# Queries ahead of values in the first stage, a reordered head of the first mixture, and mixture heads without dummy products

## The chip, the cores and the metric

The kernel runs on the 8 cores of one Trainium2 chip. Each core takes 4 of the 32 batch items; the cores exchange nothing. The metric is the device time in microseconds of the slowest core. The engines are TensorE (PE), VectorE (DVE), ScalarE (ACT), GpSimd (POOL), and SyncE (SP), whose queue issues most loads.

## The reference, cut to what matters

`x` is 32x128x128, the context `ctx` 32x120x128. Six blocks follow one another, each added to x: linear attention and a small feed-forward block, masked attention with one head and a mixture of 8 experts (two chosen), masked attention with 16 heads and a soft mixture of 16 experts, attention with 16 heads and a mixture of 8 experts (the nearest chosen). The change touches the first block and the starts of the three mixtures:

```python
# first block; _heads splits 128 into 16 heads of 8
q = softmax(_heads(layernorm(x) @ Wq.T + bq), axis=-1)
k = softmax(_heads(ctx @ Wk.T + bk), axis=-1)
v = _heads(ctx @ Wv.T + bv)
D_inv = 1.0 / sum(q * sum(k, axis=-2, keepdims=True), axis=-1, keepdims=True)
kv = einsum('bhnd,bhne->bhde', k, v)
out = q + einsum('bhnd,bhde->bhne', q, kv) * D_inv
x = x + out_as_rows @ Wp.T + bp
# first mixture, input xf = layernorm(x); xhat is xf normalised once more
w, idx = top_k(xf @ Wg, 2)
h = relu(einsum('end,edf->enf', xhat * gamma + beta, W1) + b1)
y = sum over the two chosen e, weighted by softmax(w), of (h @ W2 + b2 + xf)
```

## The kernel before, in words

Everything lives in SBUF; the work is written out by hand, one instruction list per engine, with semaphores between them. `PREP` (L111) names, for each engine, the order in which its preparing steps raise one shared semaphore, so `ready(name)` is a wait on a count. `after(name)` waits on a semaphore of the stage. `a1` is the first stage (both parts of the first block pair and the one-head attention), `m1`, `m2`, `m3` are the mixtures, `attention` is the second and third attention. On the chip 128 partitions hold tokens; the 4 batch items lie side by side in the free dimension.

First stage on TensorE (L1559 to L1593): 9 dummy products on ONE (L1562), two biases as products of one row (`biased`, L1551), keys from the context (`projected`, L1556), the value bias, values, the transposes of the normalised x (AN, L1501), two dummies (L1508), the queries (L1556), the sums and tiny products of the weight preparation, the flip of the queries, and the products of keys and values (L1591). VectorE takes the maximum of each head and subtracts it (`less`, L971, L972), sums, inverts and scales the keys (L983 to L985). ScalarE does the exponentials and copies out of PSUM (all copies are L570). After these products come the two divisions of VectorE (L1008), the scaling of queries on GpSimd (L458), their addition (L1020), the projection and the addition to x (L1042). GpSimd adds the projection's bias to x early (L423). L462, L463, L474 and L475 are GpSimd's two-input steps of the weight preparation.

Head of the first mixture: VectorE takes mean and spread; GpSimd computes two powers (L402, L404), then splits the values of the third and second attention in a high and a low half (L431, L433), prepares half of the weights (L482), and adds AN to X (L520). VectorE writes MH (L1212) and AN (L917). TensorE runs six dummies (L1513), transposes MH (L1501), four more dummies, and then, expert by expert, `up` in three products: high x high, low x high, high x low (L1937, L1938, L1941). ScalarE copies the high half (L570), VectorE subtracts for the low half (L1234). The gates are chosen on VectorE in 19 linked steps (L1251 to L1272), with one exponential on ScalarE (L763); they are transposed on TensorE in step (1, 3), copied, and used in step (2, 1), where (e, c) counts experts and quarters.

Heads of the second and third mixture: nine dummies (L1979, L2137), the transposes of MH, a copy on ScalarE (L773, L859), then the logits against the slots (L1988) and the loop of experts (`up`, L2106 to L2110). The third has three more dummies (L2140).

```python
def warm(k, n):
    for _ in range(n):
        mm(bank(k), SELX[:, SEL_QH, 0, :], SELX[:, SEL_QH, :, :], start=True, stop=True)
```

The queue of SP (L2168 to L2185) loads in this order: biases (one row), x, the first half of `early` (weights of keys and queries, identity), its second half, tiny, mid, rows, keep, and the large weights.

## Time and profile before

| | us |
|---|---|
| median of 3 runs | 317.51 (316.26 to 318.25) |
| the profiled execution | 316.28 |
| its span on the slowest core (core 7) | 314.5 |
| spans of the 8 cores | 311.2 to 314.5 |
| busy on the slowest core: PE, DVE, ACT, POOL | 274.6, 218.0, 178.4, 131.8 |

The execution's time is longer than its span by the launch around it. The profile is one execution; the busy time of an engine is no bound by itself, since the chain that ended last changes engines. The rows below are of core 7, where no other is named.

### The profile page before, as it was taken

To read this page: it belongs to the slowest core of one execution; us is meant where nothing else is said; L and a number is where in the kernel's file an instruction comes from. 1 tells how busy PE (TensorE), PEld (TensorE's weight loads), DVE (VectorE), ACT (ScalarE), POOL (GpSimd) and SP (SyncE) were. 2 spreads that over 40 slices of the span, in tenths; PEclk is the share of its full clock that TensorE was granted. 3 is DMA by queue.
4 is the path that set the end of the run, shared out by engine and by line. 5 is a ranking of instruction groups with operands and counts; after the bars stand their busy time and mean duration, and the time that the engine had idled before them with its cause. 6 is when DMAs were issued, how large, how long until landed. Compare 5 with 4: busy or idle time off the path is not lost.

```text
span 314.5 us, 6750 instructions; the slowest of 8 cores (311.2 to 314.5 us)
## 1 busy us (share of the span) xinstructions
PE 274.6 (87%) x2642; PEld 197.8 (63%) x2642; DVE 218.0 (69%) x566; ACT 178.4 (57%) x365; POOL 131.8 (42%) x144
## 2 busy tenths in 40 slices
PE   7988897779999997889787975999896898899992
PEld 2675495357888893456544764888793687466662
DVE  2266968977787676655648898678527665578995
ACT  2040447248798874568319955557743895245551
POOL 3203560699500001558045416565502492426552
PEclk9989999999999999999679999999999555599999
DMA  7994000330566620000000000000000000000000
GB/s 173 347 306 200 0 0 2 125 147 3 163 240 198 221 117 0 2 2 3 3 0 0 0 2 0 3 3 2 2 2 0 2 2 3 1 2 0 2 2 33
DMA packets 3880, 18.19 MB, mean 58 GB/s; under 512 B 856, under 2 KB 1409, under 8 KB 2441
## 3 DMA queue, kind: packets, MB, share of 16 engines
q1 hardware_dynamic: 3705, 17.52, 16.5%
q8 instruction: 21, 0.34, 0.4%
q10 hardware_dynamic: 144, 0.25, 0.3%
q14 instruction: 10, 0.08, 0.1%
HBM read 17.50 MB, written 0.26 MB: 56 GB/s over the span
## 4 chain that ended last, share of the span: by engine, by line
PE 63%; DVE 16%; ACT 14%; issue 4%; POOL 2%; DVEq 0%; ACTq 0%; POOLq 0%
PE PS L1950 7%; PE PS L1513 3%; PE PS L2043 3%; ACT MA L782 3%; DVE MA L1163 3%; PE PS L2110 2%; PE PS L2106 2%; PE PS L2107 2%; PE PS L1941 2%; PE PS L1517 2%; PE PS L1556 2%; PE PS L1937 2%; PE PS L1938 2%; PE PS L1551 2%; PE PS L1519 2%
## 5 line engine op out<-in xcount | busy, mean ns | idle before, releaser
L1950 PEld LDWEIGHTS PS<-W,MA 128*128 128x128 f32 x224 | 29.4, 192 | 4.0
L505 POOL TENSOR_TENSOR MA<-MA 120x1024 f16<-120x1024 f32 x12 | 26.2, 2187 | 12.5 <-ACT MA L720 12.4
L1950 PE MATMUL PS<-W,MA 128*128 128x128 f32 x224 | 29.5, 275 | 0.0
L745 ACT ACTIVATE MA<-PS,B1P 128x512 f32<-128x512 f32 x32 | 21.7, 679 | 8.5 <-PE PS L1941 5.1
L1163 DVE TENSOR_REDUCE MA<-PS 128x4 f32<-128x480 f32 x32 | 19.4, 652 | 10.1 <-PE PS L1803 10.1
L559 POOL TENSOR_TENSOR MA<-MA 128x512 f16<-128x512 f32 x16 | 18.5, 1158 | 16.5 <-ACT MA L868 16.5
L570 ACT ACTIVATE ANT<-PS 128x256 f32<-128x256 f32 (+2 forms) x18 | 6.8, 384 | 32.6 <-PE PS L1501 10.8
L493 POOL TENSOR_TENSOR ARS<-AVE,EXPO 128x2 f32<-128x2 f32 x4 | 3.2, 797 | 45.8 <-DVE AVE L947 45.8
L714 ACT ACTIVATE MA<-PS 120x1024 f32<-120x1024 f32 x16 | 16.4, 1025 | 4.8 <-PE PS L1837 3.7
L874 ACT ACTIVATE MA<-PS 128x512 f32<-128x512 f32 x16 | 9.6, 597 | 13.3 <-PE PS L2110 13.3
L546 POOL TENSOR_TENSOR MA<-MA 128x256 f16<-128x256 f32 x16 | 10.8, 698 | 13.2 <-ACT MA L842 13.2
L720 ACT ACTIVATE MA<-PS 120x1024 f16<-120x1024 f32 x16 | 16.3, 1019 | 0.0
L1513 PE MATMUL PS<-SELX 128*128 128x512 f16 x42 | 15.1, 498 | 0.7 <-ACT KE L613 0.7
L1383 DVE SCALAR_TENSOR_TENSOR MA<-PS,BUS,MA 128x256 f32<-128x256 f32 (+1 forms) x24 | 10.7, 479 | 6.6 <-ACT MA L835 6.6
L402 POOL TENSOR_TENSOR MF<-MF,EXPO 128x4 f32<-128x4 f32 x3 | 3.0, 1014 | 27.3 <-DVE AVE L911 27.3
L1941 PE MATMUL PS<-MHT,W 128*128 128x512 f16 x32 | 12.1, 379 | 2.3 <-DVE MHT L1234 2.3
L1470 DVE SCALAR_TENSOR_TENSOR MA<-MA,PS 128x512 f32<-128x512 f32 x16 | 10.9, 684 | 3.6 <-ACT MA L874 2.8
L1853 PE MATMUL PS<-VA,MA 120*128 120x9 f16 x128 | 11.8, 170 | 1.8 <-DVE AN L1155 1.7
L2132 PE MATMUL PS<-WB,MA 128*128 128x128 f16 x64 | 11.5, 219 | 1.9 <-DVE X L1462 1.9
L2043 PE MATMUL PS<-WD,MA 128*64 128x128 f16 x384 | 12.2, 220 | 0.9 <-POOL MA L546 0.9
L546 POOL TENSOR_TENSOR MA<-ANT,MA 128x256 f16<-128x256 f32 x16 | 10.8, 698 | 5.1 <-ACT MA L842 5.1
L1853 PEld LDWEIGHTS PS<-VA,MA 120*128 120x128 f16 x128 | 11.0, 104 | 2.8 <-DVE MA L1187 1.8
(385 smaller groups left out, 897.6 us busy)
## 6 DMA issues: line engine op xcount, KB each, us to landing
AA<-in_split SPq DMA_DIRECT2D x9, 1024.0 KB, 5.1
W<-in_w SPq DMA_DIRECT2D x2, 2048.0 KB, 16.3
MA<-in_mid SPq DMA_DIRECT2D x1, 704.0 KB, 14.9
...
```

The source lines that it names most:

```text
L505: pool.tensor_tensor(ETL[u % 3][0:S2], ET[u % 2][0:S2], ETH[u % 3][0:S2], ALU.subtract).then_inc(sem["at_etl"], 1)
L546: pool.tensor_tensor(dst[:, 1, :], HT[e % 2][:, j, :], dst[:, 0, :], ALU.subtract).then_inc(sem["m2_low"], 1)
L559: pool.tensor_tensor(HMS[n % 4][:, 1, :], HM[n % 2], HMS[n % 4][:, 0, :], ALU.subtract).then_inc(sem["m3_low"], 1)
L714: act.activation(ET[u % 2][0:S2].rearrange("p (a h) n -> p a (h n)", a=2), src, ACT.Exp, scale=float(HD) ** -0.5).then_inc(sem["at_exp"], 1)
L720: act.activation(ETH[u % 3][0:S2].rearrange("p (a h) n -> p a (h n)", a=2), src, ACT.Exp, scale=float(HD) ** -0.5).then_inc(sem["at_exp"], 1)
L745: act.activation(HID[:, c, :], bank(5 + (4 * e + c) % 3), ACT.Relu, scale=1.0 / WS, bias=B1P[:, 4 * e + c:4 * e + c + 1]).then_inc(sem["m1 ...
L1163: dve.tensor_reduce(MX[:, b, NK * j:NK * j + NK], bank(n % 2 + (6 if (b, r) == (0, 1) else 0), 0, NK * S2).rearrange("p (h k) -> p h k", h ...
L1513: mm(bank(k), SELX[:, SEL_QH, 0, :], SELX[:, SEL_QH, :, :], start=True, stop=True)
L1853: mm(bank(7, at, at + HD + 1), ETH[u % 3][0:S2, i, :], va[:, b, h, 0:HD + 1], start=True, stop=False)
L1941: mm(bank(5 + n % 3), high, flat[:, T:2 * T], start=False, stop=True).then_inc(sem["m1_up_ps"], 1)
L1950: last = mm(bank((4, 0)[(e - 1) % 2], N * b, N * b + N), HID[:, c, N * b:N * b + N], W2[:, e - 1, c, :], start=(c == 0 and b == 0), stop=( ...
L2043: last = mm(dst[SL2 * a:SL2 * a + SL2, D * b:D * b + D], HTS[e % 4][:, c, h, SL2 * b:SL2 * b + SL2], WDS[:, e, F2 * w + D * c:F2 * w + D * ...
```

## The change

It does these things:

- First stage: VectorE instead of GpSimd fills ONE, and FIRST (zero, with one row of ones). 19 dummies instead of 9 stand in front. The keys come without a bias; VectorE adds it in a pass of its own. The query bias is a product of 128 rows with FIRST. Then come the transposes of AN, three dummies on ONE instead of two others, the queries, and last the values, whose bias GpSimd adds after ScalarE's copy. GpSimd's addition of the projection bias to x stands behind the scaling of the queries. The biases are loaded for 128 partitions, behind x and `early`. The masks and three small tiles move on VectorE from ahead of the feed-forward squares to behind B1P.
- Head of the first mixture: no dummies; GpSimd's addition of AN to X, the weights, SEL2 and the slot steps stand ahead of the splits, and wait for the low half of MHT. The exponential of the gates moves from step (1, 0) to (1, 2), their transposes from (1, 3) to (2, 2), their use from (2, 1) to (3, 0). V32 lies elsewhere, so ScalarE's first step does not wait for the splits.
- Heads of the second and third mixture: no dummies.

```diff
-        BIA = WFC[0:1, 0:3 * D].rearrange("p (k d) -> p k d", k=3)
+        BIA = WFC[:, 0:3 * D].rearrange("p (k d) -> p k d", k=3)
+        FIRST = aa(2624, 128)
...
-        V32 = ma(4480, NB * D, NB, D)
+        V32 = ma(512, NB * D, NB, D)
...
-            pool.memset(ONE[:, :], 1.0)
...
-            pool.wait_ge(loaded["rows"], 32)
             pool.wait_ge(sem["a1_xn"], NB)
-            pool.tensor_tensor(X[:, :, :], X[:, :, :], BC[:, BP0, :].unsqueeze(1).to_broadcast([128, NB, D]),
-                               ALU.add).then_inc(sem["a1_xb"], 1)
...
+            pool.wait_ge(loaded["bias"], 16)
+            pool.wait_ge(sem["a1_copied"], 1)
+            pool.tensor_tensor(VV[0:S2, :, 0:D], VV[0:S2, :, 0:D], BIA[0:S2, 1, :].unsqueeze(1).to_broadcast([S2, NB, D]),
+                               ALU.add).then_inc(by("vv"), 1)
...
+            pool.wait_ge(loaded["rows"], 32)
+            pool.tensor_tensor(X[:, :, :], X[:, :, :], BC[:, BP0, :].unsqueeze(1).to_broadcast([128, NB, D]),
+                               ALU.add).then_inc(sem["a1_xb"], 1)
...
+                pool.wait_ge(sem["m1_xlo"], v("m1_xlo", 1))
+                pool.wait_ge(sem["my_xn"], v("my_xn", NB))
+                pool.tensor_tensor(X[:, :, :], X[:, :, :], AN[:, :, :], ALU.add).then_inc(sem["m1_xx"], 1)
+                pool.wait_ge(*ready("w1l", 1))
+                gain(1)
...
                 pool.wait_ge(*ready("v3"))
                 split("a3", V32[0:S2])
                 pool.wait_ge(loaded["c"], 16)
                 split("a2", C[:, :, :])
-
-                pool.wait_ge(*ready("w1l", 1))
-                gain(1)
-                for s in range(M1N):
...
-                        pool.tensor_tensor(X[:, :, :], X[:, :, :], AN[:, :, :], ALU.add).then_inc(sem["m1_xx"], 1)
...
-                            if s == 11:
-                                act.wait_ge(*ready("va3", 2))
...
-                        if (e, c) == (1, 0):
...
-                        if (e, c) == (1, 3):
+                        if (e, c) == (2, 2):
...
+                dve.memset(ONE[:, :], 1.0).then_inc(by("one"), 1)
+                step(dve.memset(FIRST, 0.0))
+                dve.memset(FIRST[0:1, :], 1.0).then_inc(by("first"), 1)
...
-                less(bank4(3, 128, S2), kq, 64)
+                dve.wait_ge(loaded["bias"], 16)
+                step(dve.tensor_tensor(kq, bank4(3, 128, S2), BIA[0:S2, 0, :].unsqueeze(1).to_broadcast([S2, NB, D]), ALU.add))
+                less(kq, kq, 64)
...
-                dve.wait_ge(loaded["mask"], 32)
-                dve.tensor_scalar(MB1[:, :], MKI[:, 0, :], 0.0, -BIG, ALU.is_equal, ALU.mult)
...
+                dve.wait_ge(loaded["mask"], 32)
+                dve.tensor_scalar(MB1[:, :], MKI[:, 0, :], 0.0, -BIG, ALU.is_equal, ALU.mult)
...
-                for _ in range(9):
-                    mm(bank(6, 0, 2 * N), table[:, 0:N], table, start=True, stop=True)
-                pe.wait_ge(loaded["bias"], 16)
-                biased(3, S2, 0)
-                biased(2, 128, 2)
+
...
+                ones(19)
                 pe.wait_ge(loaded["ct"], 16)
                 pe.wait_ge(loaded["early"], 16)
                 inc(projected(3, S2, CT, "wk0"), "kv_ps")
-                biased(0, S2, 1)
+                pe.wait_ge(loaded["bias"], 16)
+                pe.wait_ge(*ready("first"))
+                mm(bank(2), FIRST, BIA[:, 2, :].unsqueeze(1).to_broadcast([128, NB, D]), start=True, stop=False)
+                inc(turned(1, AN, "a1_xn", 1), "xn_ps")
+                ones(3)
+                after("xnt", 1)
+                inc(projected(2, 128, ANT, "wq0", begun=True), "q_ps")
                 pe.wait_ge(loaded["early2"], 16)
                 inc(projected(0, S2, CT, "wv0"), "kv_ps")
-                inc(turned(1, AN, "a1_xn", 1), "xn_ps")
-                warm_up(6, 2)
-                after("xnt", 1)
-                inc(projected(2, 128, ANT, "wq0"), "q_ps")
...
-                after("copied", 1)
+                pe.wait_ge(*ready("vv"))
+                pe.wait_ge(*ready("ones"))
...
-                        warm(5, 6)
                         turned(1, MH, "mn_xh", v("mn_xh", 1)).then_inc(sem["mn_xh_ps"], 1)
-                        warm(5, 4)
...
-                        if (e, c) == (1, 3):
...
-                        if (e, c) == (2, 1):
+                        if (e, c) == (3, 0):
...
-                warm(5, 9)
                 turned(0, MH, "mn_xh", v("mn_xh", 1)).then_inc(sem["mn_xh_ps"], 1)
...
-                warm(5, 9)
                 turned(1, MH, "mn_xh", v("mn_xh", 1)).then_inc(sem["mn_xh_ps"], 1)
                 pe.wait_ge(*ready("cents", 1))
-                warm(6, 3)
                 after("xpt", 2)
...
-            sp.dma_start(BIA.rearrange("p k d -> p (k d)"), t["rows"][0:1, BIASES:BDOWN]).then_inc(loaded["bias"], 16)
             load("x", X[:, :, :])
             sp.dma_start(EAR[:, 0:EARLY_A], t["early"][:, 0:EARLY_A]).then_inc(loaded["early"], 16)
+            sp.dma_start(BIA.rearrange("p k d -> p (k d)"), t["rows"][:, BIASES:BDOWN]).then_inc(loaded["bias"], 16)
             sp.dma_start(EAR[:, EARLY_A:N_EARLY], t["early"][:, EARLY_A:N_EARLY]).then_inc(loaded["early2"], 16)
```

How the lists change, in the rows of the program order. First TensorE at the start, before:

```order
L1562 MATMUL PS<-ONE 128x256 x9
L1551 MATMUL PS<-WFC,ONE 120x512
L1551 MATMUL PS<-WFC,ONE 128x512
L1556 MATMUL PS<-EAR,CT 120x128 x4
L1551 MATMUL PS<-WFC,ONE 120x512
L1556 MATMUL PS<-EAR,CT 120x128 x4
L1501 MATMUL PS<-EAR,AN 128x128 x4
L1508 MATMUL PS<-EAR 128x384 x2
L1556 MATMUL PS<-EAR,ANT 128x128 x4
L1578 MATMUL PS<-SET,ONE 128x512
L1581 MATMUL PS<-MA 16x128
L1582 MATMUL PS<-MA 8x8
```

and in the changed kernel (L1560 is `projected`, L1508 the transposes, L1569 the dummies on ONE):

```order
L1569 MATMUL PS<-ONE 128x256 x19
L1560 MATMUL PS<-EAR,CT 120x128 x4
L1577 MATMUL PS<-WFC,AA 128x512
L1508 MATMUL PS<-EAR,AN 128x128 x4
L1569 MATMUL PS<-ONE 128x256 x3
L1560 MATMUL PS<-EAR,ANT 128x128 x4
L1560 MATMUL PS<-EAR,CT 120x128 x4
L1586 MATMUL PS<-SET,ONE 128x512
L1589 MATMUL PS<-MA 16x128
L1590 MATMUL PS<-MA 8x8
L1591 MATMUL PS<-MA 128x128
L1501 MATMUL PS<-EAR,AA 128x128 x4
```

The queries (out of EAR and ANT) moved ahead of the values (the second EAR, CT), and the three one-row products became one of 128 rows (L1577).

GpSimd in the first stage, before (L423 adds the bias to X, L458 scales the queries):

```order
L404 TENSOR_TENSOR ARS<-AVE,EXPO 128x4
L419 COPY AA<-EAR 128x4x16
L423 TENSOR_TENSOR X<-X,ROW 128x512
L438 TENSOR_TENSOR MA<-CT,MA 128x480
L450 MEMSET AA 128x256
L452 COPY AA<-KEP 128x4 x2
L458 TENSOR_TENSOR AA<-AA 128x256 x2
L462 TENSOR_TENSOR AA<-SET,AA 128x512
L463 TENSOR_TENSOR AA<-AA,MH 128x512
```

and in the changed kernel (L438 is the values' bias, L459 scales the queries, L463 adds the bias to X):

```order
L405 TENSOR_TENSOR ARS<-AVE,EXPO 128x4
L419 COPY AA<-EAR 128x4x16
L434 TENSOR_TENSOR MA<-CT,MA 128x480
L438 TENSOR_TENSOR AA<-AA,WFC 120x4x128
L451 MEMSET AA 128x256
L453 COPY AA<-KEP 128x4 x2
L459 TENSOR_TENSOR AA<-AA 128x256 x2
L463 TENSOR_TENSOR X<-X,ROW 128x512
L467 TENSOR_TENSOR AA<-SET,AA 128x512
L468 TENSOR_TENSOR AA<-AA,MH 128x512
```

The addition to X went from ahead of the first stage's scaling to right behind it.

GpSimd in the first mixture, before (CAST and the TENSOR_TENSOR behind it are the splits into VA):

```order
L402 TENSOR_TENSOR MF<-MF,EXPO 128x4
L404 TENSOR_TENSOR ARS<-AVE,EXPO 128x4
L431 CAST VA<-MA 120x64x8
L433 TENSOR_TENSOR VA<-MA,VA 120x64x8
L431 CAST VA<-C 120x64x8
L433 TENSOR_TENSOR VA<-C,VA 120x64x8
L482 TENSOR_SCALAR MA<-W,KEP 128x512 x4
L520 TENSOR_TENSOR X<-X,AN 128x512
L522 TENSOR_TENSOR WFC<-EAR 32x1024
L524 TENSOR_TENSOR AA<-AA,EXPO 128x8
L527 TENSOR_SCALAR MA<-MA,AA 128x128 x8
```

and in the changed kernel:

```order
L403 TENSOR_TENSOR MF<-MF,EXPO 128x4
L405 TENSOR_TENSOR ARS<-AVE,EXPO 128x4
L517 TENSOR_TENSOR X<-X,AN 128x512
L487 TENSOR_SCALAR MA<-W,KEP 128x512 x4
L521 TENSOR_TENSOR WFC<-EAR 32x1024
L523 TENSOR_TENSOR AA<-AA,EXPO 128x8
L526 TENSOR_SCALAR MA<-MA,AA 128x128 x8
L427 CAST VA<-MA 120x64x8
L429 TENSOR_TENSOR VA<-MA,VA 120x64x8
L427 CAST VA<-C 120x64x8
L429 TENSOR_TENSOR VA<-C,VA 120x64x8
```

The splits went from first to last, and the addition of AN to X from behind the weights to the front.

## Rows read from the trace of the kernel before

**Rows 1.** The page: its span line and the granted clock in 40 slices.
```profile
span 314.5 us, 6750 instructions; the slowest of 8 cores (311.2 to 314.5 us)
...
PEclk9989999999999999999679999999999555599999
```

**Rows 2.** Timeline, core 7: start us, us, engine, line, tiles [idle before].
```profile
2.30 2.10 PE L1562 MATMUL PS<-ONE 128*128 128x256 bf16 x9 [2.30 <-POOL AA L412]
...
4.33 3.76 PE L1551 MATMUL PS<-WFC,ONE 1*120 1x512 f32 x4
...
7.60 1.11 DVE L917 TENSOR_SCALAR AN<-X,AMV,ARS 128x128 f32<-128x128 f32 x4 [1.22 <-POOL ARS L404]
...
8.03 2.06 PE L1556 MATMUL PS<-EAR,CT 128*120 128x128 f32 x8
...
13.86 1.06 PE L1501 MATMUL PS<-EAR,AN 128*128 128x128 f32 x4
...
15.61 2.07 PE L1556 MATMUL PS<-EAR,ANT 128*128 128x128 f32 x8
...
17.72 0.69 DVE L971 TENSOR_REDUCE AA<-PS 128x64 f32<-128x512 f32 x1 [6.18 <-PE PS L1556]
...
21.18 1.73 PE L1591 MATMUL PS<-AA 120*128 120x129 f32 x8 [0.67 <-ACT AQT L570]
...
25.43 0.56 DVE L1008 RECIPROCAL AA<-PS 128x64 f32<-128x64 f32 x1 [1.94 <-PE PS L1604]
...
46.18 1.03 PE L1683 MATMUL PS<-KEP,CT 128*120 128x128 f32 x8
```

**Rows 3.** Timeline, core 1, the products of keys and values, the first division.
```profile
20.27 1.13 PE L1591 MATMUL PS<-AA 120*128 120x129 f32 x8 [0.66 <-ACT AQT L570]
...
22.88 0.56 DVE L1008 RECIPROCAL AA<-PS 128x64 f32<-128x64 f32 x1 [0.82 <-PE PS L1604]
```

**Rows 4.** Timeline, core 7, VectorE and GpSimd in the first stage.
```profile
28.50 0.42 DVE L1020 TENSOR_TENSOR AA<-AA 128x256 f32<-128x256 f32 x1 [0.29 <-POOL AA L458]
...
37.59 1.32 POOL L474 TENSOR_TENSOR AA<-SET,AA 128x512 f32<-128x512 f32 x1 [2.58 <-DVE AA L1002]
37.69 1.24 DVE L1078 TENSOR_SCALAR SGB<-KEP,ROW 128x2 f32<-128x2 f32 x1
```

**Rows 5.** Timeline, core 7, head of the first mixture.
```profile
59.49 0.69 POOL L431 CAST VA<-MA 120x512 f16<-120x512 f32 x1
...
59.63 3.73 DVE L917 TENSOR_SCALAR AN<-X,AMV,ARS 128x128 f32<-128x128 f32 x4
59.77 0.60 PE L1501 MATMUL PS<-EAR,MH 128*128 128x128 f32 x4
...
60.40 0.60 ACT L570 ACTIVATE MHT<-PS 128x512 f16<-128x512 f32 x1 [2.00 <-PE PS L1501]
...
63.28 0.68 DVE L1234 TENSOR_TENSOR MHT<-PS,MHT 128x512 f16<-128x512 f32 x1
...
64.01 0.39 PE L1941 MATMUL PS<-MHT,W 128*128 128x512 f16 x1 [2.28 <-DVE MHT L1234]
```

**Rows 6.** Core 7, heads of the second and third mixture: timeline, chain, one window.
```profile
162.19 3.67 PE L1988 MATMUL PS<-MHT,SET 128*128 128x512 f32 x8 [0.96 <-ACT MHT L773]
...
167.58 1.51 ACT MA L782 x8
...
268.79 4.05 PE L1513 MATMUL PS<-SELX 128*128 128x512 f16 x9
...
271.40 1.12 DVE L1212 TENSOR_SCALAR MH<-X,AMV,MF 128x128 f32<-128x128 f32 x4 [1.06 <-POOL MF L402]
...
272.63 1.06 PE L1501 MATMUL PS<-EAR,MH 128*128 128x128 f32 x4
...
275.05 0.39 PE L2106 MATMUL PS<-MA,WA 128*128 128x512 f16 x1 [0.43 <-ACT MA L860]
...
273.00:276.00 3.00, 2.45 (x10) 0.95 (x9) 1.24 (x4) 1.84 (x3) 1.26 (x1) 0.81 0.00 0
```

More of the change, by code:

```diff
@@ L111 @@
 PREP = dict(
-    pool=("ones", "ind", "k2l", "betas", "fcw", "wpj", "w1g", "va3", "va3", "va2", "va2", "w1g", "sel2", "slot_rs", "slot_xn"),
+    pool=("ones", "ind", "k2l", "vv", "betas", "fcw", "wpj", "w1g", "w1g", "sel2", "slot_rs", "slot_xn", "va3", "va3", "va2", "va2"),
     scalar=("k2h", "abs", "abs", "fbv", "a8x", "betar", "ke2", "ke2", "k3h", "a1w", "o2", "w1h", "ke2", "ke2", "ke3", "ke3", "ke3", "ke3",
             "w1h") + ("wh",) * PIECES + ("set", "set"),
-    vector=("scales", "compared", "scales", "bdv", "bda", "wfc", "compared", "masks", "sgb",
-            "cents", "k3l", "b1p", "consts", "w1l", "v3", "slot_stats", "slot_aggr", "slot_mv", "w1l", "bdx") + ("wl",) * PIECES,
+    vector=("one", "first", "scales", "compared", "scales", "bdv", "bda", "wfc", "compared", "cents", "k3l", "b1p", "masks", "sgb",
+            "consts", "w1l", "v3", "slot_stats", "slot_aggr", "slot_mv", "w1l", "bdx") + ("wl",) * PIECES,
     tensor=("sums_ps", "tiny_ps", "sums_ps", "bda_ps", "low_ps", "betar_ps", "ke2_ps", "ke2_ps", "k3_ps", "a1w_ps", "o2_ps", "beta_ps",
@@ L509, in m1 @@
                 rstd(v, "mn")
+                pool.wait_ge(sem["m1_xlo"], v("m1_xlo", 1))
[3 more added lines that the diff above has]
+                gain(1)
+                own = (IDN[0:2 * E2, E2 * i:E2 * i + E2].unsqueeze(2).to_broadcast([2 * E2, E2, SL2]) for i in range(2))
+                pool.tensor_tensor(SEL2.rearrange("p k (a n) -> p (k a) n", a=2), *own, ALU.add).then_inc(by("sel2"), 1)
+                pool.wait_ge(*ready("slot_mv"))
+                pool.tensor_tensor(SRS, SRS, EXPO[:, :], ALU.pow).then_inc(by("slot_rs"), 1)
+                pool.wait_ge(*ready("slot_rs"))
+                for k in range(8):
+                    last = pool.tensor_scalar(SE[:, k, :], SE[:, k, :], SMV[:, k, 0:1], SRS[:, k:k + 1], ALU.subtract, ALU.mult)
+                last.then_inc(by("slot_xn"), 1)
                 pool.wait_ge(*ready("v3"))
@@ L1104, in a1 @@
                 last.then_inc(by("consts"), 1)
+                dve.wait_ge(*ready("masks"))
                 for h in range(2):
@@ L1548, in keys, with projected, ones @@
                     mm(dst, SELX[:, SEL_KL, k, :], KHL[stage][:, 1, :], start=False, stop=True).then_inc(by(f"ke{stage[1]}_ps"), 1)
-                def biased(k, rows, bias):
-                    mm(bank(k, 0, 512, rows), ONE[0:1, 0:rows], BIA[:, bias, :].unsqueeze(1).to_broadcast([1, NB, D]), start=True, stop=False)
-                def projected(k, rows, source, w):
+                def projected(k, rows, source, w, begun=False):
                     for b in range(NB):
-                        last = mm(bank(k, D * b, D * b + D, rows), source[:, b, :], early(w), start=False, stop=(b == NB - 1))
+                        last = mm(bank(k, D * b, D * b + D, rows), source[:, b, :], early(w), start=not begun, stop=(b == NB - 1) or not begun)
                     return last
-                pe.wait_ge(*ready("ones"))
+                pe.wait_ge(*ready("one"))
                 table = ONE[:, :].bitcast(BF16)
-                for _ in range(9):
-                    mm(bank(6, 0, 2 * N), table[:, 0:N], table, start=True, stop=True)
-                pe.wait_ge(loaded["bias"], 16)
-                biased(3, S2, 0)
-                biased(2, 128, 2)
+                def ones(n):
+                    for _ in range(n):
+                        mm(bank(6, 0, 2 * N), table[:, 0:N], table, start=True, stop=True)
+                ones(19)
                 pe.wait_ge(loaded["ct"], 16)
@@ L1961, in m1 @@
                                     last.then_inc(sem["m1_dn_ps"], 1)
-                        if (e, c) == (1, 3):
+                        if (e, c) == (2, 2):
                             after("top", 19)
```

17 lines of the change are left out of this document (4 added, 13 removed).

## The prediction

> **What bounds the kernel now.** I read the page first. Its span line gives 314.5 us on the slowest core and 311.2 us on the fastest, so the cores differ by 3.3 us, and the clock line shows where TensorE is held at 1.2 GHz for long (the four 5s, through the third attention) [rows 1]. The execution took 316.28 us, 1.8 us around the span; the median of the three timed runs is 317.51, which is 1.2 us above it. I make the sum against this execution and add the 1.2 us at the end. Then I read the timeline of core 7 at each place that the change touches, and of core 1 to see what a fast core does otherwise.
>
> In the first stage the reader is to see one chain on TensorE: two products of one row with the biases, keys, the value bias, values, then the transposes of the normalised x, and only then the queries [rows 2]. AN is complete at 8.71 (7.60 plus 1.11), but its transposes start at 13.86 and the query product ends at 17.68; VectorE sits idle for 6.18 us until then. The page's clock line says 9 tenths here, but durations say otherwise: eight 128x128 f32 passes take 2.06 to 2.07 us at 8.03 and at 15.61, and the same eight take 1.03 us at 46.18 [rows 2]. That is the ratio of 1.2 to 2.4 GHz: every product up to the queries' ran at the low level, although TensorE had hardly been idle since 2.30. Core 1 shows the price later on: its K-V products take 1.13 us instead of 1.73, and its first division comes 2.61 us after their start, on core 7 4.25 us [rows 2, 3].
>
> In the head of the first mixture TensorE waits 2.28 us for VectorE's low half of MHT [rows 5]. The four AN instructions in front of it take 3.73 us; the same four took 1.11 us at 7.60 [rows 2, 5]. GpSimd splits the value tensors in exactly that time (from 59.49). In the heads of the second and third mixture nine dummies run before the transposes: 4.05 us in the third, ending 272.84, while MH is complete at 272.52 [rows 6]. There the dummies are slightly late for the work and yet what TensorE has done when its clock comes back.
>
> **First stage.** The dummies start when VectorE has filled ONE. GpSimd's release came at 2.30; with ONE first on an idle VectorE I take 1.1. Nineteen at 0.23 us (2.10 over 9) end at 5.5. The keys need `early`, whose landing no row shows: it was there at 8.03, when TensorE came to it, and is now issued one place sooner; I take 6, between the dummies' end and that bound. So keys end at 8.0 at the low clock. Behind them: the query bias as a full 128-row product, 0.92 us at the high clock (3.67 over 4, [rows 6]) or 1.9 at the low (3.76 over 2, [rows 2]); four transposes, 0.60 or 1.06 [rows 2, 5]; the copy ANT, 0.60 [rows 5] and 0.1 of latency; queries, 1.03 or 2.07. At the high clock they end at 11.2, at the low one at 13.7, against 17.68. From there to the K-V products it was 3.5 us (17.68 to 21.18: two VectorE passes, three more, one wait). With the high clock that gives 14.7, and 15.1 because TensorE's queued sums, tiny products and flip stand in front; values (1.03), their copy (0.6) and GpSimd's new bias add (1.3, as the two-input 128x512 one at 37.59, [rows 4]) give 14.2, so they are just covered. With the low clock the values' branch becomes the late one (13.7+2.1+0.7+1.3 = 17.8) and the queued products, behind ScalarE's absolute values, bring it to about 20. The K-V start moves by 6.1 or by 1.2 us. Then core 1's 2.61 us replaces core 7's 4.25: another 1.6 us. VectorE's added bias pass for the keys (0.69, like the reduce at 17.72) lies beside TensorE's query work; uncovered it costs 0.7. The bias load grows from one row to 128 and moves behind `early`; 192 KB sit ahead of `early2`, whose user, the values, now has 10 us: nothing, or up to 1 us if it lands late.
>
> The move of X plus bias on GpSimd costs something: it now runs right behind the second query scaling, just when VectorE wants to add OO and QK, both in SBUF (L1020, 0.42 us at 28.50). Rows 4 show what that does: the tiny SGB instruction, two columns, lasts 1.24 us and ends at 38.93 with GpSimd's L474 (38.91). So L1020 waits for most of the 1.3 us; VectorE is then the bound up to x itself. Price 0 to 1.3; I take 1.2, the nearer row. The Trainium skill, "SBUF — State Buffer", section "SBUF: two separate sides", says that GpSimd and a VectorE instruction with two SBUF inputs hold one port pair exclusively for a whole instruction. By that rule the full 1.2 is paid here, and the mixture's 3.73 goes back to 1.11; by a rule of shared bandwidth each would be half. This trace agrees, since the end times coincide.
>
> The masks moved on VectorE lie ahead of squares that TensorE did not wait for; in their new place they fill an idle stretch before the scores: nothing. I take -6.0 for the stage: 6.1+1.6-1.2 = 6.5, less 0.5 for one short low stretch such as core 7 had. Bounds: -7.7 (no port wait) and +0.5 (low clock, port wait, bias load late).
>
> **Head of the first mixture.** With no GpSimd work between the two powers and X+AN, AN takes 1.11: done at 60.74. MH's transposes end at 60.37 now, at about 60.1 without dummies in front; the copy ends at 60.7, the low half (0.68) at 61.5 instead of 63.96. TensorE's third product goes from 64.01 to 61.5: -2.5. Everything behind keeps its distance, the gates' transposes move two to three steps later and get more slack, and the splits, now last on GpSimd, have until the second attention. On the other side the ten dummies go and TensorE has only the transposes and two short products to do until 61.5. If the clock falls there, the dense steps behind run at half speed for a while: 0 to +2.7 (the price of the third head, below). Before, it was idle for 2.28 us in one piece and stayed up [rows 5]; so I take 0.
>
> **Heads two and three.** Third: transposes end with MH, 272.8 instead of 273.69, so the loop starts at 274.15 instead of 275.05: -0.9. But the clock, low since the attention, rose only at about 274.1 (0.81 over 273 to 276 means 1.14 us at half; [rows 6]), 5.3 us after the dummies had begun at 268.79. Now TensorE idles there. If the loop takes as long to bring it up, 5.3 us run at half speed, which costs 2.7, as TensorE is the bound there; at best the transposes are enough and it costs 0. The slowest of eight cores counts, so I take 2.7: net +1.8. Second: the same 0.9 saved, and four 512-column f32 products at 1.9 instead of 0.92. ScalarE's exponentials behind them need 1.51 us per step [rows 6], which hides part: the first product is 1.0 late, each further one 0.4. Bounds 0 and 2.2; I take 1.8, near the upper, for the slowest core again: net +0.9.
>
> **Sum.** -6.0 -2.5 +1.8 +0.9 = -5.8. 316.3 - 5.8 = 310.5; with the 1.2 us to the median 311.7 us. About 1% (3.2 us) is what a measurement of this kernel can tell from no change.
>
> **Rivals.** (a) The first stage stays at the low clock, as it did up to 17 us before. For it: nineteen dummies are only ten more. Against it: the stretch of one-row products, after which it was still low, is replaced by full ones. Then the stage gives 1.2+1.6-1.2 = 1.6 or less, and 317.5-1.6-2.5+2.7 = 316.1 us. The Trainium skill, "TensorE: Matmul & The Clock Gate", section "What's actually happening", calls the throttled clock the resting state, which activity lifts; by it the full rows should win over (a). (b) The clock is up by itself in both later heads, since the products bring it up at once: 317.5-6.5-2.5-0.9-0.9 = 306.7. Against it: the 5.3 us above. (c) Slower: without dummies the clock falls in the first mixture's head and does not return for as long as in the third attention, where it was low for four slices of 7.9 us [rows 1] in spite of busy products. Half of 31 us is 15.5 on a loop bound by TensorE: 317.5-8.5+15.5+2.7 = 327. It decides from 18 us of low clock beyond the forecast's. Against it: the mixture's products are 512 columns and full height, and the stretch of that loop shows 9 in the clock line [rows 1]. (d) The edit does less than it says: the landing of `early` or of the broad bias holds TensorE until 10. Then 3 us go and it is 314.7.
>
> **Chances.** Forecast (308.5 to 314.3) 0.58; (b) 0.13; (a) and (d), within 1%, together 0.22; (c) and lesser forms of it beyond +1% 0.07. So faster 0.71, same 0.22, slower 0.07. The range 307.0 to 316.5 leaves out (c), part of (b) and the tail of (a).
>
> **What would show it.** In the changed profile: queries' product ending near 11 with passes at 1.03 us; first division near 18 to 19 instead of 25.43; L1020's successor stretched to about 1.6 us; AN in the first mixture at 1.11 and the wait of 2.28 gone or under 0.7; the loop of the third mixture beginning about 0.9 us after MH's copy allows and its first products at half clock; logits of the second at 1.9. I am wrong if the first stage's f32 passes stay at 2.06, or if the first mixture's loop shows a granted clock of 0.5.

## The result and the profile after

The changed kernel takes 322.91 us (median of four runs, 321.95 to 323.45) where the kernel before takes 316.88 (four runs): a ratio of 1.0161, 95% interval 1.0121 to 1.0202. It is slower by 6 us. The forecast was 311.7, faster.

The page of the changed kernel: its span line, and the granted clock in 40 slices of 8 us (core 5, the slowest).

```profile
span 320.2 us, 6711 instructions; the slowest of 8 cores (316.4 to 320.2 us)
...
PEclk9997999699699999996558997999999755589999
```

Against [rows 1] the span is 5.7 us longer. New are a 6 in the eighth slice (56 to 64 us), which is the first mixture's head, and a 6 in the eleventh (80 to 88), which is its loop; around the second mixture's head (144 to 176 us) the line reads 6558, where 67 stood before. I read core 7, as before; its span is 316.4, the shortest of the eight.

First the first stage on core 7 (timeline: start, duration, engine, line, tiles, idle time before it).

```profile
6.38 1.10 PE L1560 MATMUL PS<-EAR,CT 128*120 128x128 f32 x8 [1.09 <-DMA EAR<-in_early]
...
8.33 1.11 DVE L918 TENSOR_SCALAR AN<-X,AMV,ARS 128x128 f32<-128x128 f32 x4 [1.21 <-POOL ARS L405]
...
10.52 1.16 PE L1560 MATMUL PS<-EAR,ANT 128*128 128x128 f32 x8 [0.36 <-ACT ANT L573]
...
16.14 1.06 PE L1600 MATMUL PS<-AA 120*128 120x129 f32 x8
...
18.67 0.56 DVE L1014 RECIPROCAL AA<-PS 128x64 f32<-128x64 f32 x1 [0.83 <-PE PS L1613]
...
21.60 1.26 POOL L463 TENSOR_TENSOR X<-X,ROW 128x512 f32<-128x512 f32 x1
21.74 1.40 DVE L1026 TENSOR_TENSOR AA<-AA 128x256 f32<-128x256 f32 x1 [0.29 <-POOL AA L459]
```

The queries run right behind AN (9.44), at 1.16 us instead of 2.07, and end at 11.68 instead of 17.68. The products of keys and values start at 16.14 instead of 21.18, the first division at 18.67 instead of 25.43 [rows 2]. VectorE's addition lasts 1.40 us beside GpSimd's addition to X, where it took 0.42 [rows 4].

Next the head of the first mixture.

```profile
52.80 1.11 DVE L1219 TENSOR_SCALAR MH<-X,AMV,MF 128x128 f32<-128x128 f32 x4 [0.46 <-POOL MF L403]
...
53.83 1.11 DVE L918 TENSOR_SCALAR AN<-X,AMV,ARS 128x128 f32<-128x128 f32 x4
...
54.97 0.69 DVE L1241 TENSOR_TENSOR MHT<-PS,MHT 128x512 f16<-128x512 f32 x1
...
55.72 0.39 PE L1948 MATMUL PS<-MHT,W 128*128 128x512 f16 x1
```

AN takes 1.11 us instead of 3.73, and the third product comes at 55.72 instead of 64.01 [rows 5]. Up to here the kernel is 8.3 us ahead. Now the loop of experts (L925 and L931 make low halves of weights, L1284 to L1286 a bias, L1305 is the accumulation of an expert into X).

```profile
63.94 1.90 ACT L639 ACTIVATE W<-MA 128x2048 f16<-128x2048 f32 x1
...
64.29 0.16 DVE L1271 TENSOR_TENSOR SM<-SM 128x4 f32<-128x4 f32 x1
...
67.87 0.20 ACT L764 ACTIVATE SM<-SM 128x4 f32<-128x4 f32 x1
...
68.17 0.30 DVE L1274 TENSOR_SCALAR SM<-SM 128x4 f32<-128x4 f32 x1 [3.72 <-ACT SM L764]
...
69.72 2.29 DVE L925 TENSOR_TENSOR W<-MA,W 128x2048 f16<-128x2048 f32 x1
...
72.60 1.25 DVE L1285 CAST WPJ<-WPJ 32x128 f16<-32x128 f32 x1
...
74.40 2.48 DVE L931 SCALAR_TENSOR_TENSOR WG<-AA,WG 128x512 f16<-128x512 f32 x4
...
76.81 1.11 DVE L1305 SCALAR_TENSOR_TENSOR X<-PS,SMALL,X 128x128 f32<-128x128 f32 x4
...
77.97 2.08 PE L1957 MATMUL PS<-W,MA 128*128 128x128 f32 x8 [4.40 <-DVE X L1305]
...
87.88 0.38 PE L1944 MATMUL PS<-MHT,W 128*128 128x512 f16 x1
```

Read from the bottom up. TensorE's `down` product of the third expert waits 4.40 us for VectorE's first accumulation into X, since it writes the bank that this reads. VectorE has no idle time between 68.17 and that accumulation, but 3.72 us right before: it waits for ScalarE's exponential of the gates, and that now stands in step (1, 2), behind the 1.90 us copy of W (step (1, 1)), three further copies of weights and two ReLUs. Before, this wait was 0.34 us:

```profile
71.88 0.16 DVE L1264 TENSOR_TENSOR SM<-SM 128x4 f32<-128x4 f32 x1
...
72.08 0.20 ACT L763 ACTIVATE SM<-SM 128x4 f32<-128x4 f32 x1 [1.28 <-DVE SM L1264]
...
72.39 0.17 DVE L1267 TENSOR_SCALAR SM<-SM 128x4 f32<-128x4 f32 x1 [0.34 <-ACT SM L763]
...
74.76 2.29 DVE L924 TENSOR_TENSOR W<-MA,W 128x2048 f16<-128x2048 f32 x1 [1.15 <-ACT W L636]
...
80.20 1.11 DVE L1298 SCALAR_TENSOR_TENSOR X<-PS,SMALL,X 128x128 f32<-128x128 f32 x4
...
83.23 1.05 PE L1950 MATMUL PS<-W,MA 128*128 128x128 f32 x8
```

Then the accumulation ended (81.31) 1.9 us ahead of the product that needs it (83.23, L1950 there). From the end of the linked step that the exponential reads to the accumulation's start it was 8.2 us (72.04 to 80.20); now it is 12.4 (64.45 to 76.81). The wait for the exponential is 3.4 longer (3.72 less 0.34), but a wait of 1.15 us for W that stood behind it before is gone, as W is now copied ahead of the exponential. So the exponential's place is 2.2 of these 4.2 us on core 7; on the seven other cores VectorE waits 4.9 to 6.7 us for it. The second part is GpSimd's splits (L427, L429), which are now last on its list and run beside VectorE's small steps. Core 1 shows it best:

```profile
71.76 0.61 POOL L427 CAST VA<-MA 120x512 f16<-120x512 f32 x1
...
72.46 1.19 POOL L429 TENSOR_TENSOR VA<-MA,VA 120x512 f16<-120x512 f32 x1
...
72.56 1.14 DVE L1278 TENSOR_TENSOR SMALL<-SMALL,SM 128x32 f32<-128x32 f32 x1
...
76.50 1.21 DVE L1284 TENSOR_SCALAR WPJ<-WPJ 32x128 f32<-32x128 f32 x1
```

L1278 works on 32 columns and took 0.24 us on core 7 before, and L1284 took 0.21. With two further steps this comes to 2.5 us on core 1.

And behind the wait the clock is down: eight `down` passes take 2.08 us at 77.97. Windows of core 7 (busy time of PE, PEld, DVE, ACT, POOL with counts, granted clock, DMA share, GB/s):

```profile
76.00:78.00 2.00, 0.03 (x1) 0.04 (x1) 2.00 (x7) 0.00 (x0) 1.93 (x1) 0.90 0.25 37
78.00:80.00 2.00, 2.00 (x9) 1.77 (x9) 2.00 (x4) 0.00 (x0) 0.00 (x0) 0.50 0.85 295
...
84.00:86.00 2.00, 2.00 (x9) 1.39 (x8) 0.76 (x2) 0.76 (x2) 0.00 (x0) 0.50 0.21 86
86.00:88.00 2.00, 2.00 (x10) 1.87 (x10) 0.69 (x1) 0.45 (x1) 0.00 (x0) 0.54 0.00 0
88.00:90.00 2.00, 2.00 (x15) 1.51 (x13) 0.62 (x2) 1.85 (x4) 0.00 (x0) 1.00 0.00 0
```

All eight cores wait here, for 3.4 to 4.7 us, and all are at half clock behind it for 7 to 10 us.

The heads of the second and third mixture:

```profile
159.72 1.11 DVE L1219 TENSOR_SCALAR MH<-X,AMV,MF 128x128 f32<-128x128 f32 x4 [1.06 <-POOL MF L403]
...
162.32 5.67 PE L1994 MATMUL PS<-MHT,SET 128*128 128x512 f32 x8 [0.96 <-ACT MHT L774]
...
272.46 1.11 DVE L1219 TENSOR_SCALAR MH<-X,AMV,MF 128x128 f32<-128x128 f32 x4 [1.06 <-POOL MF L403]
...
275.56 0.59 PE L2112 MATMUL PS<-MA,WA 128*128 128x512 f16 x1 [1.45 <-ACT MA L861]
...
279.04 0.38 PE L2116 MATMUL PS<-MA,WA 128*128 128x512 f16 x1
```

The logits start 1.5 us behind MH (160.83) instead of 2.1, but take 5.67 us instead of 3.67. The third loop starts 2.0 us behind MH instead of 2.5, and its products take about 0.6 us instead of 0.39 until 279.

**Where the time went.** From the timelines of all cores I take five marks and give the mean over the eight cores of each stretch between them: the start of the products of keys and values (KV), the first complete product of the first mixture (P3), the start of the first accumulation (A0), the end of the last one (A7), the end of the second mixture's logits (LG), the end of the last instruction. In us:

| kernel | to KV | KV-P3 | P3-A0 | A0-A7 | A7-LG | LG-end | end |
|---|---|---|---|---|---|---|---|
| before | 20.7 | 41.6 | 16.2 | 37.7 | 58.6 | 136.2 | 311.0 |
| after | 16.0 | 40.2 | 22.9 | 40.9 | 59.7 | 136.8 | 316.6 |
| difference | -4.7 | -1.4 | +6.8 | +3.3 | +1.1 | +0.6 | +5.6 |

The differences are taken before rounding. So 6.1 us are won up to P3, 10.0 are lost in the first mixture's loop (P3-A7), 1.7 in the later heads (with the attentions between them). Executions with a disturbed die are left out of every time below, which leaves e6 a single one, and e5's row in the later table is the mean of six cores. The same table for the experiments stands behind them; a difference of a few tenths in it is no finding, as the granted clock falls at other places from core to core.

### The profile page after: what moved, and what is told of

Read it like the earlier page. It is cut to its first block, busy times and chain, and to the rows that moved or that the text cites. A ratio compares the mean times of both kernels' runs of the same rounds, so it can differ in the third digit from the quotient of the medians.

```text
span 320.2 us, 6711 instructions; the slowest of 8 cores (316.4 to 320.2 us)
## 1 busy us (share of the span) xinstructions
PE 271.3 (85%) x2618; PEld 196.5 (61%) x2618; DVE 218.4 (68%) x570; ACT 178.2 (56%) x365; POOL 127.2 (40%) x144
## 3 DMA queue, kind: packets, MB, share of 16 engines
q1 hardware_dynamic: 3847, 17.71, 16.2%
## 4 chain that ended last, share of the span: by engine, by line
PE 61%; DVE 17%; ACT 12%; issue 5%; POOL 2%; DMA 2%; DVEq 0%; SPq 0%; ACTq 0%
PE PS L1957 7%; DVE MA L1170 3%; PE PS L2049 3%; PE PS L2112 2%; PE PS L2116 2%; PE PS L2113 2%; ACT MA L783 2%; PE PS L1944 2%; PE PS L1945 2%; PE PS L1948 2%; PE PS L1524 2%; PE PS L1846 2%; PE PS L1526 2%; PE PS L1525 2%; PE PS L1508 2%
## 5 line engine op out<-in xcount | busy, mean ns | idle before, releaser
L1957 PEld LDWEIGHTS PS<-W,MA 128*128 128x128 f32 x224 | 30.6, 199 | 8.5 <-DVE X L1305 4.2
L1957 PE MATMUL PS<-W,MA 128*128 128x128 f32 x224 | 30.9, 283 | 3.7 <-DVE X L1305 3.7
L717 ACT ACTIVATE MA<-PS 120x1024 f32<-120x1024 f32 x16 | 16.4, 1027 | 5.7 <-PE PS L1846 5.5
L723 ACT ACTIVATE MA<-PS 120x1024 f16<-120x1024 f32 x16 | 16.3, 1021 | 0.0
L2112 PE MATMUL PS<-MA,WA 128*128 128x512 f16 x32 | 13.1, 409 | 1.4 <-ACT MA L861 1.4
L1944 PE MATMUL PS<-MHT,W 128*128 128x512 f16 x32 | 13.3, 416 | 0.8 <-ACT MHT L573 0.8
L1945 PE MATMUL PS<-MHT,W 128*128 128x512 f16 x32 | 13.4, 418 | 0.0
L1948 PE MATMUL PS<-MHT,W 128*128 128x512 f16 x32 | 13.2, 413 | 0.0
L2113 PE MATMUL PS<-MA,WA 128*128 128x512 f16 x32 | 13.0, 407 | 0.0
## 6 DMA issues: line engine op xcount, KB each, us to landing
W<-in_w SPq DMA_DIRECT2D x2, 2048.0 KB, 16.8
```

Source lines behind the costliest of these rows:

```text
L717: act.activation(ET[u % 2][0:S2].rearrange("p (a h) n -> p a (h n)", a=2), src, ACT.Exp, scale=float(HD) ** -0.5).then_inc(sem["at_exp"], 1)
L723: act.activation(ETH[u % 3][0:S2].rearrange("p (a h) n -> p a (h n)", a=2), src, ACT.Exp, scale=float(HD) ** -0.5).then_inc(sem["at_exp"], 1)
L1944: mm(bank(5 + n % 3), high, flat[:, 0:T], start=True, stop=False)
L1945: mm(bank(5 + n % 3), low, flat[:, 0:T], start=False, stop=False)
L1948: mm(bank(5 + n % 3), high, flat[:, T:2 * T], start=False, stop=True).then_inc(sem["m1_up_ps"], 1)
L1957: last = mm(bank((4, 0)[(e - 1) % 2], N * b, N * b + N), HID[:, c, N * b:N * b + N], W2[:, e - 1, c, :], start=(c == 0 and b == 0), stop=( ...
```

## The experiments

Theory A: the exponential's later place makes VectorE late, TensorE waits, and its clock falls in the wait. Rivals: the splits beside VectorE; the landing of the weights; the missing dummies in the head. The runs stand in three groups (e1 to e4, e5 to e8, e9 to e11), each of one chip with its own runs of the kernel before. The changed kernel itself was run only with the result above, so what is set against it below, and e7 against e1, compares profiled executions of different chips; the ratios to the kernel before (1.016 for the changed kernel) bear it out where they are given.

**e1, the exponential back**

```diff
-                        if (e, c) == (1, 2):
+                        if (e, c) == (1, 0):
                             act.wait_ge(sem["m1_top"], v("m1_top", 14))
```

> The changed kernel with one edit: ScalarE's exponential of the gates back in step (1, 0) of the first mixture. In the changed kernel TensorE waits 4.40 us (core 7) for VectorE's first accumulation into X, and then runs about 10 us at 1.2 GHz. Theory A (the exponential's later place holds VectorE for 3.7 us, and this wait is handed on): VectorE's idle time before the reciprocal of the gates falls from 3.72 to under 0.5, the first accumulation comes 2.4 us sooner or more (the copy of W on ScalarE then stands behind the exponential), TensorE's wait is 1 to 2.5 us, and if that is too short for the clock to fall, the time is 322.9 - 2.4 - 5 = 315.5; if it falls all the same, 320. Theory B (GpSimd's splits, now inside the loop, are what makes VectorE late): the wait stays above 3.5 and the time within 1 us of 322.9. Theory C (landing of the split weights): no change either.

314.7 us, ratio to before 0.979 (0.968 to 0.990). Core 7:

```profile
65.94 13.08 POOL L526 TENSOR_SCALAR MA<-MA,AA 128x128 f32<-128x128 f32 x8
...
66.74 0.20 ACT L764 ACTIVATE SM<-SM 128x4 f32<-128x4 f32 x1 [0.70 <-DVE SM L1271]
...
67.05 0.17 DVE L1274 TENSOR_SCALAR SM<-SM 128x4 f32<-128x4 f32 x1 [0.34 <-ACT SM L764]
...
67.47 1.90 ACT L639 ACTIVATE W<-MA 128x2048 f16<-128x2048 f32 x1
...
74.91 1.11 DVE L1305 SCALAR_TENSOR_TENSOR X<-PS,SMALL,X 128x128 f32<-128x128 f32 x4
...
75.40 1.05 PE L1957 MATMUL PS<-W,MA 128*128 128x128 f32 x8
...
78.97 0.61 POOL L427 CAST VA<-MA 120x512 f16<-120x512 f32 x1
```

VectorE waits 0.34 us, the accumulation is early enough, and TensorE has no wait for it on any core. This one line is worth 7.4 us at the mean of the cores' ends. Theory A stands, but the gain is larger than I gave it: the accumulation comes 6.0 us sooner behind P3, not 2.4. The rest is the splits. In the changed kernel VectorE idles, and GpSimd gets through its slot scaling (L526) and on to the splits; here VectorE is at its long steps by then, GpSimd's eight scalings take 13.08 us instead of 6.22, and the splits begin at 78.97, behind the accumulation. The late exponential had brought both.

**e2, the splits behind the first accumulation**

```diff
+                pool.wait_ge(sem["m1_acc"], v("m1_acc", 1))
                 pool.wait_ge(*ready("v3"))
                 split("a3", V32[0:S2])
```

> The changed kernel with one edit: GpSimd's splits of the values for the second and third attention wait for VectorE's first accumulation into X, so that they no longer run beside VectorE's steps in front of it. Theory A (the exponential): VectorE's three steps on WPJ take 0.8 us again instead of 2.4, TensorE's wait goes only from 4.4 to about 2.8, the time to 321.3, or to 316 if the shorter wait keeps the clock up. Theory B (the splits are the cause): the wait goes under 1 us and the time to 314.

322.2 us, ratio 1.001 (0.991 to 1.012). VectorE's wait for the exponential is still 4.9 to 5.4 us; TensorE's wait falls to 2.3 or 2.4 on all cores. P3-A0 is 20.3 instead of 22.9: the splits are 2.6 of the 6.8 us, and worth that only while the exponential is late. After this shorter wait the clock still falls, on the eight cores for 3 to 7 us.

**e3, both**

> The changed kernel with both edits: the exponential in step (1, 0) and the splits behind the first accumulation. Theory A+B with the clock as the second half of the price: TensorE's wait goes to under 1 us, its granted clock stays up through the first mixture, the stretch from the first complete product of the first mixture to its last accumulation goes from 64 us (mean of the cores) back to 54 or 55, and the time to 322.9 - 9 = 314. Theory C (the loop is slow for another reason, such as the weights' DMA or the missing dummies in the head): the wait goes, but the stretch stays above 60 us and the time above 319.

317.1 us (314.2 to 317.6), ratio 0.983 (0.971 to 0.994); its stretches are those of e1 within 0.8 us. The loop is 55.1 us from P3 to A7, as in e1. With the exponential in place the splits cost nothing in the profiled executions; that the median is 2.4 us above e1's has no cause on record. And as the loop is short again with the same loads and the same head without dummies, theory C falls.

**e4, dummies in the wait**

```diff
+                            if (e, c) == (3, 0):
+                                warm(1, 18)
                             if c == 0 and e >= 3:
                                 after("acc", e - 2 + (e > 4))
```

> The changed kernel with one edit: 18 dummy products of 512 columns (3.9 us at 2.4 GHz) on TensorE in front of its wait for the first accumulation, on a bank that nobody uses then. The wait's end doesn't move. If the low clock behind the wait comes from TensorE's idle time in it: granted clock 1.0 from 78 to 88 us, and the time 322.9 - 5 = 318. If the clock falls for another reason (the head without dummies, power), the time is 322.9 or up to 0.5 more.

321.6 us, ratio 1.008 (1.003 to 1.014). Core 0, windows as above:

```profile
76.00:78.00 2.00, 2.00 (x11) 0.88 (x9) 1.93 (x4) 0.41 (x1) 0.81 (x1) 1.00 0.00 0
78.00:80.00 2.00, 2.00 (x10) 0.78 (x8) 2.00 (x5) 0.00 (x0) 0.00 (x0) 1.00 0.00 0
80.00:82.00 2.00, 1.15 (x9) 0.97 (x8) 2.00 (x6) 0.00 (x0) 0.00 (x0) 1.00 0.11 25
82.00:84.00 2.00, 2.00 (x15) 1.52 (x14) 1.36 (x3) 0.00 (x0) 0.00 (x0) 1.00 0.90 319
```

P3-A0 is 23.1 (22.9 in the changed kernel), and A0-A7 goes from 40.9 to 38.2, which is e1's. So TensorE's idle time is what brings the clock down. Three cores have no low clock in the loop here; on the other five it still falls, 2.1 to 2.5 us after the products start again, for about 3 us; what brings it down there, after only 0.8 to 1.2 us of idle time, isn't shown.

The 2.7 us are thus only a part of the clock's price. All of it shows in the stretch from the third expert's first `down` product, the one that waits, to A7. With the steps in the changed order it takes 35.7 us where TensorE neither waits in it nor loses its clock (three cores of e1, five of e8), 37.4 to 37.5 with about 3 us of it at half clock (e2, e4), 39.0 to 39.1 with about 7 (e2, e6, the changed kernel), and 39.9 to 40.5 with 9 to 10: the low clock costs about half of its length. The changed kernel's mean is 39.8, so about 4 of the 10.0 us are the clock's. Of the others, 4.9 are the product's later start behind P3, and the last 1.2 were only moved: the gates' products now follow it, and the stretch is 34.5 us in the kernel before and in e11, where they stand ahead of it. (The three add up to 10.0 within 0.2, as the kernel before has short waits for ScalarE.) I had put 5 us on the clock. The median is only 1.3 us below the changed kernel's, as LG-end came out 1.5 longer in this run; by the ratios it is 1.008 against 1.016. The Trainium skill, "TensorE: Matmul & The Clock Gate", section "What's actually happening", calls the throttled clock the default that activity releases; this run agrees as far as it goes, as dummies in the wait kept the clock up on three cores and shortened the low stretch on five.

**e5, the first stage's part alone** (on the kernel before)

> The kernel before with the first-stage part of the change alone (queries ahead of values, biases, dummies, GpSimd's bias of X behind the scaling of the queries, masks). Theory A (the parts add up; only the first mixture's part loses): the products of keys and values start 4.7 us sooner (mean of the cores: 16.0 instead of 20.8), everything behind keeps its length, the first mixture's loop stays at 54 us, and the time is the one of before less 4 to 5 us: 312.5. Rival (what the first stage gains is lost later, since the loads of the weights or VectorE's preparing steps don't come sooner with it): the start moves by 4.7, the first mixture's loop gets longer by 3 or more, and the time is within 1.5 us of before.

316.0 us, ratio 0.993 (0.980 to 1.006). KV comes 4.7 us sooner, as after; but KV-P3 is 1.2 longer (the stretched addition among it) and P3-A0 0.6. The loop is 54.7 us (53.8 before). Of the 4.7 us, 2.8 are left at A7 and 1.8 at the end, and the ratio's interval does not exclude 1; I had expected 4 to 5. The rival, a loop longer by 3 us or more, falls.

**e6, the first mixture's part alone** (on the kernel before)

> The kernel before with the first mixture's part of the change alone (no dummies in its head, GpSimd's splits last, exponential in (1, 2), transposes of the gates in (2, 2), their use in (3, 0)). Theory A: the first complete product comes 1.2 us sooner (mean), the stretch from it to the last accumulation is 64 us instead of 54, and the time is 8 to 9 us above before: 325. Rival (the loss needs the earlier first stage too): the stretch stays below 58 us and the time at 317 or under.

324.9 us (one execution, so no ratio), where before took 316.1 to 319.4 on the chip. KV-P3 is 2.8 us shorter, and P3-A7 63.0 instead of 53.8. TensorE waits 3.4 to 5.1 us for the accumulation on all cores, VectorE 3.7 to 6.7 for the exponential. The loss is in this part alone and needs nothing of the others.

**e7 and e8, the dummies back** (e7: the changed kernel with e1's edit, and `warm(5, 9)`, `warm(5, 9)`, `warm(6, 3)` back; e8: `warm(5, 6)` and `warm(5, 4)` too)

> The changed kernel with the exponential in step (1, 0) and the dummy products of the second and third mixture's heads back in place. Against the same kernel without them (314.7 us), if the dummies are worth what the granted clock shows (second head 17 us at 1.2 GHz instead of 10 to 14, third 34 instead of 27 to 31): the third mixture is shorter by 1.5 us and the second by 0.7, time 312.5. Rival (dummies only delay the transposes, 0.9 us in each head, and the clock comes back no sooner): 316.

> As e7_later_dummies, with the ten dummies of the first mixture's head back too. Without them the clock is low for 3.4 to 10 us around the first mixture's head on most cores, which it was not before. If that costs: the stretch from the first complete product to the first accumulation goes from 16.9 to 16.5 us, and the time to 312. If it is hidden behind ScalarE and VectorE: the same time as e7_later_dummies, or 0.3 more for the later transposes.

e7: 313.1 us, ratio 0.985 (0.971 to 0.998); e8: 312.7, ratio 0.983 (0.976 to 0.991), the lowest mean end of the study and below both kernels; e7 and e8 can't be told apart by their times. A7-LG is 0.7 us shorter with the dummies than in e1, and LG-end 0.3, which alone would be no finding: they give back more than they delay. In the first mixture's head they bring nothing that P3-A0 shows (16.9 in both), as VectorE bounds that stretch, though without them the clock is low there on most cores. They bring it in A0-A7, which TensorE bounds and which is 0.8 us shorter in e8: the third expert's first `down` product starts 1.36 us behind A0 on all eight cores of e8, and 1.9 to 2.0 behind it on the seven cores of e7 whose clock was low in the head (1.37 on the eighth, whose clock was not). That is 0.6 us of the mean; the rest goes with waits for ScalarE.

**e9, the bias of X into GpSimd's idle time** (on e8)

```diff
+            pool.wait_ge(loaded["rows"], 32)
+            pool.tensor_tensor(X[:, :, :], X[:, :, :], BC[:, BP0, :].unsqueeze(1).to_broadcast([128, NB, D]),
+                               ALU.add).then_inc(sem["a1_xb"], 1)
             pool.wait_ge(loaded["bias"], 16)
             pool.wait_ge(sem["a1_copied"], 1)
```

> As e8_all_dummies, with GpSimd's addition of the projection bias to X between the two splits of the first attention (L434) and the bias of the values, where GpSimd is idle for 2.8 us on core 7 of the changed kernel. If it is the shared port that stretches VectorE's second addition (1.40 us instead of 0.42, 21.74 in the changed kernel): that addition takes 0.42 again, the stretch from the products of keys and values to the first complete product of the first mixture goes from 40.4 to 39.4 us, and the time falls by 1.0. Rival: now it runs beside VectorE's two-input steps on keys and queries (10.8 to 13.1), which then take 0.7 to 1.3 us longer, the products of keys and values start that much later, and the time stays.

313.8 us, ratio 0.982 (0.969 to 0.994). The second addition on core 7:

```profile
24.09 0.42 DVE L1026 TENSOR_TENSOR AA<-AA 128x256 f32<-128x256 f32 x1 [0.29 <-POOL AA L462]
```

It is at 0.42 or 0.43 us on all eight cores (1.40 on all eight in e8), and KV-P3 is 0.8 shorter: the port costs 1.0 us in the instruction and 0.8 in the stretch, where the forecast had 1.2. KV starts 0.7 us later in this run, so that nothing is left of it at the end. One of VectorE's steps on the keys is lengthened on core 7 (0.92 us instead of 0.69) and not on core 0; much of the 0.7 goes with the clock of the first products (keys at 2.03 us on four cores, on two in e8), which the next run takes up. The Trainium skill, "SBUF — State Buffer", section "SBUF: two separate sides", speaks of one port pair, held for the whole instruction; the rows agree with it: in the changed kernel the addition ended at 23.14, 0.28 us behind GpSimd's instruction (22.86).

**e10, nine dummies at the start** (on e8; `ones(9)`)

> As e8_all_dummies, with 9 dummies in front of the keys instead of 19. TensorE then has nothing to do from about 3.2 to 6.3 us. If the dummies bring the clock up and their absence leaves it low (the forecast's rival (a)): keys, query bias, transposes and queries take 2.06, 1.9, 1.06 and 2.07 us, the products of keys and values start at 19 to 20 us instead of 16.4, and the time is 3 us above e8_all_dummies. If the order and the full rows alone do it: within 0.5 us of it.

314.0 us, ratio 0.985 (0.977 to 0.994). On core 7:

```profile
6.28 2.03 PE L1560 MATMUL PS<-EAR,CT 128*120 128x128 f32 x8 [3.12 <-DMA EAR<-in_early]
...
9.81 0.94 PE L1508 MATMUL PS<-EAR,AN 128*128 128x128 f32 x4
...
11.44 1.16 PE L1560 MATMUL PS<-EAR,ANT 128*128 128x128 f32 x8 [0.36 <-ACT ANT L573]
```

With nine dummies the keys run at 1.2 GHz (2.03 us) on all eight cores; with nineteen, on two of eight in e8. But in both the clock is up by the queries (1.16 to 1.22 us here; in e8 1.16 on seven cores and 1.39 on one). KV is 0.5 us later. So it is not the ten more dummies that bring the clock up by the queries: rival (a)'s low first stage does not come back without them. That the row of keys, bias and transposes behind one another does it is what is left; no run takes that row apart.

**e11, the gates' transposes back in (1, 3) and (2, 1)** (on e8, the exponential in (1, 0))

> As e8_all_dummies, with the gates' transposes, their copy and their use back in the steps of the kernel before, (1, 3) and (2, 1), the exponential staying in (1, 0). If it is the exponential's place alone that decided: the same time within 0.7 us, with at most a wait of TensorE at (1, 3) of under 1 us. If the later transposes were needed for the reordered head: TensorE waits 1 us or more for the gates there, and the stretch from the first complete product to the first accumulation grows by as much.

313.4 us, ratio 0.982 (0.973 to 0.992), P3-A0 16.9. Of the three moves in the gates' steps only the exponential's mattered.

The stretches of all runs, as above:

| kernel | to KV | KV-P3 | P3-A0 | A0-A7 | A7-LG | LG-end | end |
|---|---|---|---|---|---|---|---|
| e1 | 16.6 | 40.5 | 16.9 | 38.2 | 59.6 | 137.4 | 309.2 |
| e2 | 16.5 | 40.3 | 20.3 | 39.8 | 60.0 | 137.3 | 314.2 |
| e3 | 16.3 | 40.2 | 16.9 | 38.2 | 60.4 | 137.0 | 308.9 |
| e4 | 16.2 | 40.0 | 23.1 | 38.2 | 59.9 | 138.3 | 315.7 |
| e5 | 16.0 | 42.8 | 16.8 | 37.9 | 58.3 | 137.4 | 309.2 |
| e6 | 20.6 | 38.8 | 21.9 | 41.2 | 58.9 | 136.7 | 318.0 |
| e7 | 16.6 | 40.5 | 16.9 | 38.4 | 58.8 | 137.1 | 308.2 |
| e8 | 16.4 | 40.4 | 16.9 | 37.6 | 58.6 | 136.6 | 306.4 |
| e9 | 17.1 | 39.6 | 16.9 | 37.6 | 58.8 | 136.9 | 307.0 |
| e10 | 16.9 | 40.4 | 16.9 | 38.0 | 59.0 | 136.6 | 307.8 |
| e11 | 17.0 | 40.1 | 16.9 | 37.9 | 58.8 | 136.9 | 307.6 |

## Why the prediction was wrong

**The step that failed** is in the head of the first mixture: "Everything behind keeps its distance, the gates' transposes move two to three steps later and get more slack". I gave the transposes' move a look and the exponential's none, though the diff moves it too, from (1, 0) to (1, 2) on ScalarE. VectorE can't go on without it. On ScalarE's list there are, between the two places, a copy of 1.90 us, more weight copies and two ReLUs, and behind the exponential on VectorE's list stand 2.3 us of low halves, the bias steps and 2.5 us more before the accumulation that TensorE needs. That is a wait added, and I did not name what was queued behind it. It was priced at 0, and P3-A7 is 10.0 us longer, about 4 of them TensorE's clock behind its wait; e1 takes 8.7 of them back (63.9 to 55.1), and e6 shows the loss with this part of the change alone (9.2). The sum of the forecast has no term for any of this.

**The splits.** "The splits, now last on GpSimd, have until the second attention" was true of who waits for them, and silent on whom they run beside. The port that I had priced in the first stage acts here too: 2.6 us (e2), but only as long as the exponential is late (e1, e3).

**First stage, -6.0.** Measured on core 7: KV -5.0 (forecast -6.1), KV to the first division 2.53 instead of 4.25 (forecast 2.61), the addition +0.98 (forecast +1.2). The queries end at 11.68 (forecast 11.2); behind them TensorE's queued sums, which I had let cost 0.4 us, wait for ScalarE until 13.82 and hold KV until 16.14, not 15.1. To P3, first stage and head together, core 7 gains 8.3 where -8.5 was forecast. Right in its sum for that core; the mean of the cores is -6.1. Core 7 was one of two cores whose products of keys and values ran at low clock before, so it had more to win than the fast cores, and the slowest of eight is another one afterwards (core 5). That was an error of its own: I took a slow core's gain for the kernel's.

**Head of the first mixture, -2.5.** AN at 1.11, the wait of 2.28 gone; e6, where it stands alone, gives -2.8. The clock did fall in this head, on seven of eight cores. I took 0 for it; e7 against e8 shows 0.6 us, which come out only behind A0.

**Later heads, +0.9 and +1.8.** Measured +1.1 and +0.6; by e7 against e1, 0.7 and 0.3. The second's mechanism came as told (logits 5.67 us). In the third I had the low clock lasting 5.3 us from the loop's start; on core 7 it lasted 3.4.

**Rivals.** (c), the slower one, had the clock fall in the first mixture's head and stay down for 31 us, at 15.5. The clock did fall in this mixture and the kernel was slower, but some 20 us further on, out of TensorE's wait, for 7 to 10 us, and it cost about 4. (a) and (b) fell: the first stage came up to 2.4 GHz, the later heads didn't. (d) showed on seven cores as a wait of 0.4 to 1.7 us for the broad bias, ahead of transposes that had to wait for AN as well.
